# Attention in a one-core kernel: probabilities stationary, values moving, scores in two halves of eight heads

### What does this kernel compute?

```python
scores = einsum('bhqd,bhkd->bhqk', q, kj) * SCALE        # q = layernorm(x), k = v = ctx
scores = where(causal, -inf, scores)
exp_c = exp(scores - scores.max(-1))
out = einsum('bhqk,bhkd->bhqd', exp_c / exp_c.sum(-1), vj)
x = x + tanh(g_xattn[0]) * out
# then: routed low-rank layer, long convolution, top-2 mixture of 8 experts
```

### What was edited?

The product with the values has the turned probabilities as its stationary operand and 17 columns of values as its moving one, so that its result has the queries on the partitions; the copy of the outputs and their transposition go, and VectorE reads OB directly. Scores and maxima are made in two halves of eight heads (two banks each), and the first half of batch b+1 is issued on TensorE ahead of the last two products with values of batch b-1. The addition to X follows one batch behind instead of two. OB and the shared tile swap places on VectorE and in the later stages.

```diff
-            def score(b):
-                for r in range(NG):
+            def score(b, half):
+                groups = (2 * half, 2 * half + 1)
+                for r in groups:
                     if b > 0 and r % 2 == 0:
-                        pe.wait_ge(shifted, 2 * b - 1 + r // 2)
+                        pe.wait_ge(shifted, 2 * b - 1 + half)
...
                 for j in range(G):
                     h = 8 * (j // 2) + 2 * r + j % 2
-                    last = pe.matmul(OB[32 * j:32 * j + 32, r * P:(r + 1) * P], va[b % 2][:, h, :], pt[r % 2][:, j, :],
+                    last = pe.matmul(OB[:, h * OH:h * OH + HD + 1], pt[r % 2][:, j, :], va[b % 2][:, h, 0:HD + 1],
                                      start=True, stop=True, skip_group_check=True)
...
-            def turn_out(b):
-                pe.wait_ge(os_done, b + 1)
...
-            for b in range(NB + 2):
+            score(0, 0)
+            for b in range(NB + 1):
                 if b < NB:
-                    score(b)
+                    score(b, 1)
                 if b + 1 < NB:
                     turn_query(b + 1)
                 if 1 <= b <= NB:
                     turn_probs(b - 1, 0)
                     turn_probs(b - 1, 1)
-                if b >= 2:
-                    turn_out(b - 2)
                     weigh_values(b - 1, 0)
                     turn_probs(b - 1, 2)
                     weigh_values(b - 1, 1)
                     turn_probs(b - 1, 3)
+                    if b + 1 < NB:
+                        score(b + 1, 0)
...
                     weigh_values(b - 1, 2)
                     weigh_values(b - 1, 3)
...
-                if b > 0:
-                    copy_out(b - 1)
                 if b < NB:
                     exponent(b, 1)
...
-            def largest_scores(b):
-                dve.wait_ge(scores_done, b + 1)
-                dve.tensor_reduce(mx[:, :], scores[:, :]..., AX.X, ALU.max).then_inc(max_done, 1)
+            def largest_scores(b, half):
+                dve.wait_ge(scores_done, 2 * b + half + 1)
+                if b > 0:
+                    dve.wait_ge(shifted, 2 * b - 1 + half)
+                dve.tensor_reduce(mx[:, half * 8:(half + 1) * 8], scores[:, half * 1024:(half + 1) * 1024]...,
+                                  AX.X, ALU.max).then_inc(max_done, 1)
...
+            largest_scores(0, 0)
             for b in range(NB):
-                largest_scores(b)
+                largest_scores(b, 1)
                 shift(b, 0)
                 shift(b, 1)
+                if b + 1 < NB:
+                    largest_scores(b + 1, 0)
...
-                if b >= 2:
-                    add_attention(b - 2)
+                if b >= 1:
+                    add_attention(b - 1)
...
-            norm(range(0, 2))
-            add_attention(NB - 2)
-            norm(range(2, 4))
+            norm(range(0, 4))
             add_attention(NB - 1)
```

More of the change, by code:

```diff
@@ L146, in flamingo_two_layers @@
         mx = sb("mx", [P, NH])
-        os_ = sb("os", [P, NG, P])
         on = sb("on", [P, DM])
@@ L245, in flamingo_two_layers @@
         pv_done = sem("pv_done")
-        os_done = sem("os_done")
-        o_turned = sem("o_turned")
         attn_done = sem("attn_done")
@@ L350, in flamingo_two_layers @@
         TURNED = (bank[0], bank[3], bank[0], bank[1])
-        ROUTED = (bank[2], bank[6])
+        ROUTED = (bank[2], bank[7])
         BASE = (bank[4], bank[5], bank[0], bank[1])
-        GATES = (bank[3], bank[7])
+        GATES = (bank[3], bank[6])
         FIRST = 2
@@ L475, in keys_by_heads @@
                 pool.wait_ge(loaded_ct[b % 2], (b // 2 + 1) * 16)
-                pool.wait_ge(scores_done, b - 1)
+                pool.wait_ge(scores_done, 2 * (b - 1))
                 for odd in range(2):
@@ L664, in turn_query @@
                     pe.wait_ge(qh_done, b)
-                if b >= 4:
-                    pe.wait_ge(attn_done, b - 3)
                 for c in range(2):
@@ L685, in weigh_values @@
                     if b > 0:
-                        pe.wait_ge(os_done, b)
+                        pe.wait_ge(out_step, b * 2)
                 pe.wait_ge(pt_done, b * NG + r + 1)
@@ L689, in weigh_values @@
                     h = 8 * (j // 2) + 2 * r + j % 2
-                    last = pe.matmul(OB[32 * j:32 * j + 32, r * P:(r + 1) * P], va[b % 2][:, h, :], pt[r % 2][:, j, :],
+                    last = pe.matmul(OB[:, h * OH:h * OH + HD + 1], pt[r % 2][:, j, :], va[b % 2][:, h, 0:HD + 1],
                                      start=True, stop=True, skip_group_check=True)
                 last.then_inc(pv_done, 1)
-            def turn_out(b):
-                pe.wait_ge(os_done, b + 1)
-                pe.wait_ge(qh_done, min(b + 4, NB))
-                if b > 0:
[L699 to L702, removed]
             pairs = [0]
@@ L732, in _ @@
                     turn_probs(b - 1, 1)
-                if b >= 2:
-                    turn_out(b - 2)
-                if 1 <= b <= NB:
                     weigh_values(b - 1, 0)
@@ L747, in _ @@
                     warm_up(12, OB)
+                    score(1, 0)
             pe.wait_ge(loaded_lora, 16)
@@ L951, in copy_query @@
                 if b >= 2:
-                    act.wait_ge(scores_done, b - 1)
+                    act.wait_ge(scores_done, 2 * (b - 1))
                 act.activation(qh[b % 2][:, :, :], TB[:, 0:DM].rearrange("p (c s) -> p c s", c=2), ACT.Copy).then_inc(qh_done, 1)
@@ L961, in copy_probs @@
                                ACT.Copy).then_inc(pt_done, 1)
[L963 to L967, removed]
             def exponent(b, half):
@@ L1135, in _ @@
             await_deviations()
-            TB = bank[7]
+            OB = bank[6]
             def query(b):
@@ L1143, in query @@
                                   ALU.mult).then_inc(xn_done, 1)
-            def largest_scores(b):
-                dve.wait_ge(scores_done, b + 1)
-                dve.tensor_reduce(mx[:, :], scores[:, :].rearrange("p (g k) -> p g k", g=NH), AX.X, ALU.max).then_inc(max_done, 1)
+            def largest_scores(b, half):
+                dve.wait_ge(scores_done, 2 * b + half + 1)
+                if b > 0:
+                    dve.wait_ge(shifted, 2 * b - 1 + half)
+                dve.tensor_reduce(mx[:, half * 8:(half + 1) * 8], scores[:, half * 1024:(half + 1) * 1024].rearrange("p (g k) -> p g k", g=8),
+                                  AX.X, ALU.max).then_inc(max_done, 1)
             def shift(b, half):
-                if half == 0:
-                    dve.wait_ge(max_done, b + 1)
+                dve.wait_ge(max_done, 2 * b + half + 1)
                 if b > 0:
@@ L1164, in then @@
                     dve.wait_ge(out_step, b * 2 + k)
[L1166 to L1175, removed]
+                dve.wait_ge(pv_done, (b + 1) * NG)
+                o = OB[:, :].rearrange("p (h d) -> p h d", d=OH)
+                then(1, dve.reciprocal(rsum[:, :], o[:, :, HD]))
+                then(2, dve.tensor_tensor(on[:, :].rearrange("p (h d) -> p h d", d=HD), o[:, :, 0:HD],
+                                          rsum[:, :].unsqueeze(2).broadcast_to([P, NH, HD]), ALU.mult))
                 dve.scalar_tensor_tensor(out=X[:, b, :], in0=on[:, :], scalar=tg[:, 0:1], in1=X[:, b, :], op0=ALU.mult,
@@ L1209, in _ @@
                     next_statistics(range(4 + 2 * b, 6 + 2 * b))
-                if b >= 2:
-                    add_attention(b - 2)
-            dve.wait_ge(stats_done, EARLY)
-            add_up(range(EARLY))
+                if b >= 1:
+                    add_attention(b - 1)
+                if b == EARLY:
+                    dve.wait_ge(stats_done, EARLY)
+                    add_up(range(EARLY))
             await_deviations()
-            norm(range(0, 2))
-            add_attention(NB - 2)
-            norm(range(2, 4))
+            norm(range(0, 4))
             add_attention(NB - 1)
```

### What does the profiler show before the change?

The page is one execution under the profiler, slowest core; times in us unless marked ns, Lnnn a source line. Parts: engine busy times, 40 slices in busy tenths (PEclk is TensorE's granted clock), DMA queues, the critical chain, the costliest instruction groups (busy, mean ns, idle before and its releaser), DMA issues.

```text
span 345.4 us, 7021 instructions
## 1 busy us (share of the span) xinstructions
PE 306.7 (89%) x2003; PEld 238.2 (69%) x2004; DVE 227.6 (66%) x484; ACT 127.2 (37%) x222; POOL 221.4 (64%) x228
## 2 busy tenths in 40 slices
PE   4989889888999959687888999999999999999861
PEld 1455555576878848445357888888888888888751
DVE  4899898888798998956524454455455544554554
ACT  2377787763330021022023434343334434343410
POOL 6699972414667849573604399989799998303662
PEclk9999999999999999995899999999999999999995
DMA  5862299999933000471311335353526260101426
GB/s 159 261 220 92 82 329 343 347 343 341 324 109 146 2 0 0 194 265 46 121 47 31 95 126 182 113 176 119 206 81 228 91 228 30 46 30 32 134 85 194
DMA packets 35445, 51.78 MB, mean 150 GB/s; under 512 B 3328, under 2 KB 29920, under 8 KB 35040
## 3 DMA queue, kind: packets, MB, share of 16 engines
q1 hardware_dynamic: 28832, 28.44, 25.6%
q0 software_dynamic: 6016, 20.98, 17.4%
q10 hardware_dynamic: 576, 2.10, 1.6%
HBM read 33.91 MB, written 17.59 MB: 149 GB/s over the span
## 4 chain that ended last, share of the span: by engine, by line
PE 62%; DVE 12%; ACT 7%; POOL 6%; issue 5%; DMA 5%; SPq 1%; POOLq 1%; DVEq 0%; ACTq 0%
PE pair L893 25%; PE scores L893 9%; PE scores L899 7%; PE pair L678 4%; ACT pr L972 3%; DVE z L1279 2%; POOL sorted_x L561 2%; DMA X<-in_x 2%; POOL gy L605 2%; PE bank L690 2%; DVE pr L1157 1%; PE scores L799 1%; PE pair L799 1%; PE pair L769 1%; PE pair L801 1%
## 5 line engine op out<-in xcount | busy, mean ns | idle before, releaser
L893 PE MATMUL pair<-s2h,h1h 128*128 x92 | 38.1, 414 | 1.4 <-issue 1.4
L545 POOL TENSOR_TENSOR kv<-CT 128x512 f32<-128x512 f32 x32 | 32.8, 1046 | 8.3 <-PE pair L801 5.8
L893 PE MATMUL pair<-s2h,h1l 128*128 x92 | 36.0, 392 | 0.0
L893 PE MATMUL pair<-s2l,h1h 128*128 x92 | 35.9, 390 | 0.0
L1058 ACT ACTIVATE a<-a 128x512 f32<-128x512 f32 x23 | 14.6, 633 | 50.0 <-DVE a L1440 50.0
L1440 DVE TENSOR_TENSOR a<-pair,B 128x512 f32<-128x512 f32 x23 | 15.9, 692 | 23.5 <-PE pair L893 23.5
L1069 ACT ACTIVATE a<-a 128x512 f32<-128x512 f32 x23 | 14.5, 632 | 42.0 <-DVE a L1462 42.0
L993 ACT ACTIVATE HN<-X,mrs,rstd 128x256 f32<-128x256 f32 x20 | 10.5, 589 | 51.8 <-POOL mrs L465 51.8
L893 PE MATMUL pair<-s3h,h2h 128*128 x92 | 26.2, 285 | 2.4 <-DVE h2l L1426 2.4
L501 POOL TENSOR_TENSOR s2l<-raw,s2h 128x2048 fp32r<-128x2048 f32 x6 | 27.7, 4617 | 0.5
L899 PE MATMUL scores<-ident,a 128*128 128x128 f32 x184 | 25.3, 276 | 1.6 <-ACT a L1058 1.1
(11 more groups left out here) (220 smaller groups left out, 833.6 us busy)
## 6 DMA issues: line engine op xcount, KB each, us to landing
raw<-in_w POOLq DMA_DIRECT2D x16, 512.0 KB, 3.9
raw<-in_w POOLq DMA_DIRECT2D x8, 1024.0 KB, 6.0
sorted_x<-zeros SPq DMA_DIRECT2D x8, 1024.0 KB, 10.3
xg<-sorted_x SPq DMA_DIRECT2D x23, 128.0 KB, 2.0
sorted_y<-yt SPq DMA_DIRECT2D x23, 128.0 KB, 1.7
B<-kernels SPq DMA_DIRECT2D x1, 2048.0 KB, 9.6
sorted_y<-zeros SPq DMA_DIRECT2D x2, 1024.0 KB, 10.7
B<-in_b ACTq DMA_DIRECT2D x1, 2048.0 KB, 7.1
```

The costliest lines, as they stand in the source:

```text
L545: pool.tensor_tensor(o, kk.unsqueeze(3).broadcast_to(shape), kk.unsqueeze(2).broadcast_to(shape), ALU.mult).then_inc(kv_done, 1)
L893: last = pe.matmul(o, a[:, j, :], w[:, bass.ds(e % 2, 1), j, :].rearrange("p o n -> p (o n)"), start=(j == 0 and m == 0), stop=(j == n_k - ...
```

### How long did it take before?

| | before |
|---|---|
| device time, median of 3 (lowest to highest) | 350.06 us (349.97 to 351.19) |
| profiled execution: its time / its span | 347.58 / 345.4 us |
| mean granted TensorE clock | 0.973 |
| busy in the span: PE, PEld | 306.7, 238.2 us |
| busy in the span: DVE, ACT, POOL | 227.6, 127.2, 221.4 us |
| stretch 41 to 49 us (8 us): PE, PEld | 7.27, 4.58 us |
| stretch 41 to 49 us (8 us): DVE, ACT, POOL | 7.30, 5.61, 7.62 us |

### Did it help?

New time over old: 1.159, so slower.

The changed kernel takes 410.83 us in the median of four runs (405.69 to 416.75); the ratio to the kernel before is 1.159 (95% interval 1.153 to 1.165). The profiled execution took 405.69 us with a span of 403.9 us, 58.5 us more than before.

The account below looks back on a forecast made before the run. The chain of attention batches, with TensorE nearly full, was taken to bound the kernel: net +1.9 us TensorE a batch less 0.9 waiting, +1.0 over some seven periods, +7, about -1 at the tail, giving 356.5 us, between 351 and 363.

Parts of the forecast that it names:

- No engine alone sets the period, and a change of it reaches the end undiminished: Attention stage: the 7.18 us chain passes through ScalarE, VectorE and TensorE; later work waits, so period changes carry through fully.
- The price of the new passes: Product with values on TensorE: 32 passes a batch at 0.116 us each, about 3.7 us, 2.0 more than before.
- The halved scores: Score products on TensorE: two halves using two row groups each cost between 1.15 and 2.3 us, say 0.5 more.
- What takes away TensorE's waiting: Attention batches: first half's scores and last values fill TensorE while ScalarE and VectorE work, removing about 0.9 us of waiting.
- The way to 347 us: Attention stage: score halves overlap fully, waiting vanishes, period falls to 6.9 us, kernel takes 347 us; faster had chance 0.12.

### Why was the prediction wrong?

The main cause is TensorE's clock. The changed attention stage runs at half clock, 1.2 GHz, from about 45 to 130.5 us, and that costs about 40 of the 56 us that the change costs (405.69 us against some 350). Two kernels show it. With 128 columns of values in place of 17 in the same passes (which computes another product and serves for the time alone), or with eight 256-column matmuls a batch added between the 17-column passes, the clock stayed at 1.00 through the stage: more work, less time. They took 367.41 and 366.38 us in the median, and their lowest times are 40.76 and 39.96 us below the changed kernel's 405.69; their next stage began at 91.66 and 92.42 us instead of 127.66. The other 16 us or so are the added work itself at full clock, since the period of a batch is 9.27 us there instead of 7.18.

Point by point:

- **No engine alone sets the period, and a change of it reaches the end undiminished: half right.** It does reach the end: the next stage begins 54.65 us later of a span that grew by 58.5. But from the fall of the clock on, TensorE alone sets the period, 16.75 us.
- **The price of the new passes: the step that failed.** The sum put 32 passes a batch at 3.7 us by the router's product (16 passes with 8 moving columns in 1.85 us), a row read where the clock was 1.00, and took this price, and with it the full clock, for the whole stage without saying so. At that clock the price was good: 16 passes took 1.90 us in the chain, 3.8 a batch. At half clock 16 took 3.53 us. TensorE did not wait more ahead of the fall: it was busy in 7.66 of the 8 us from 36 to 44, against 7.27 of those from 40 to 48 in the kernel before, and in 7.66 of those from 40 to 48 in both kernels that kept 1.00. Nor was it the long addition of VectorE just ahead of the fall (2.45 us at 39.82 us), as those two had it as well (2.19 and 2.17 us).
- **The halved scores: mis-sized.** "Say 0.5 more" a batch was 1.05: eight passes in two row groups took 1.06 us, as 16 in four had taken 1.07. With the halves alone the clock held and the kernel took 357.65 us, 7.7 more than before; a batch took 7.85 us.
- **What takes away TensorE's waiting: too high.** 0.9 us a batch was credited, though TensorE was idle in only 0.73 of the 8 us from 41 to 49 of the kernel before, some 0.65 a batch. Its work grew by about 3.8 - 1.7 + 1.05 - 0.6 = 2.6 us a batch, and the period at full clock by 9.27 - 7.18 = 2.1, so about 0.5 was won. With these two sizes right and all eight batches counted, the sum at full clock would have been near 350 + 8 x 2.1 = 367 us, which is where the two kernels that kept their clock stand. That is above the 363 us at which the stated range ended, so the range was too low even without the clock.
- **The way to 347 us: not worked out.** With score halves that overlap fully, the prediction's own terms still leave 2.0 - 0.6 = 1.4 us more TensorE work a batch, so a period of 6.9 us would have needed 1.7 us of waiting to take away.
- **The two parts cost more together than apart.** With the product alone changed and whole scores the kernel took 369.41 us: the clock fell in the values or just behind them and came back behind masks and scores, about 31 us of half clock in all (the clock that its 3 us stretches lack, doubled). With the scores halved as well it did not come back for 85 us. 19.5 and 7.7 us add up to 27, and the change cost 56. The half issued ahead is not needed for this: with both halves issued together at the old place the clock stayed low but for some 4 us, and the kernel took 404.20 to 417.88 us, as the changed kernel took 405.69 to 416.75.

The Trainium skill, "TensorE: Matmul & The Clock Gate", Part 1, has TensorE at 2.4 GHz once it has been busy for a while and at 1.2 GHz after idle time. Here the trace differs: by its records TensorE was busy for 8.00 of each 8 us at a granted clock of 0.50, for nine such stretches in a row from 49 to 121 us, and the clock stayed at 1.00 when the same passes had other matmuls between them; the measurement decides. The same page of the Trainium skill, Part 3 ("Packing small matmuls"), says that matmuls in different row groups of the array run side by side; the trace agrees, with 16 passes in four row groups in 1.07 us and 8 in two in 1.06.

What stays open: why the clock held for more than two batches of these passes, from 23.57 to about 45 us, before it fell; how much each kind of pass adds to the fall, as no width between 17 and 128 columns was tried; and whether the whole scores bring the clock back by their passes in four row groups or by something else that was halved with them, such as VectorE's maxima.

### What carries over to other kernels?

When a change swaps the stationary and the moving operand, price it at both clocks, and look at the granted clock of the stretch, since a TensorE shown as fully busy can be at half speed. If the clock falls, try a cheap matmul between the loads: here it was worth far more than it cost (0.20 us a batch against about 40 us of the kernel). Splitting a product so that fewer row groups run side by side can keep its time and halve its work, as eight passes took the 1.06 us of sixteen, so two halves can cost twice the whole.

### What did the runs show of the hardware?

TensorE, busy throughout, stayed at half clock for 85 us on end, and with 256-column matmuls between its loads, eight a batch, it stayed at full clock. These cost far less than by themselves: 0.20 us a batch for eight, where 1.04 us would be expected from the four masks of 512 columns, as many columns, in a batch of the kernel before. An addition of VectorE that takes 0.48 us stretched to 2.45 us while GpSimd subtracted beside it; that the one caused the other is not shown, as nothing was run on this. The lines are from the changed kernel's timeline, 34 to 52 us, the last from that of 50 to 75 us:

```profile
39.63 2.35 POOL L498 TENSOR_TENSOR s1l<-raw,s1h 128x1024 fp32r<-128x1024 f32 x1
39.82 2.45 DVE L1152 SCALAR_TENSOR_TENSOR X<-on,tg,X 128x256 f32<-128x256 f32 x1
...
52.22 0.48 DVE L1152 SCALAR_TENSOR_TENSOR X<-on,tg,X 128x256 f32<-128x256 f32 x1
```
